# Attention and mixture-of-experts layer: the residual kept in the output, the routed results added there by the scatter

## The diff under test

The table of double rows is gone. The base is stored straight into the output's rows. The gathers fetch 1 KB rows of y alone, also for the first tiles, so no index is doubled and no gather comes in halves. The scatter carries an addition: the routed result is added to the row that lies in the output. VectorE copies the routed result out of PSUM instead of adding the base to it. Slots without a token now hold numbers beyond the tokens, each its own; the gather skips them, and the scatter writes them to spare rows (12,160 of them) that lengthen the output and are cut off at the end. The fill values come with the constants, which grow by 256 columns. SyncE loads all ten first index slots before it stores the last base; GpSimd issues eight gathers, waits for the last base and then begins to scatter. The waits on counts of stores are adapted in TensorE's, ScalarE's and VectorE's code as well.

```diff
--- before.py
+++ after.py
@@ -34,7 +34,6 @@
 BODIES = ROUTED // UNROLL
 REST = ROUTED - BODIES * UNROLL
 TABLE = EXPERTS * TOKENS + ROUTED * P
-EMPTY = TOKENS
 EXPERTS_IN = 16 * 2 * BATCH
 EPS = 1e-8
 SCALE = 1.0 / D ** 0.5
@@ -47,7 +46,9 @@
 C_BASE = C_REV + EXPERTS
 C_STEP = C_BASE + EXPERTS
 C_TOK = C_STEP + 1
-C_END = C_TOK + TILES
+C_EMPTY = C_TOK + TILES
+C_END = C_EMPTY + 2 * P
+SPARE = (EXPERTS + ROUTED) * P
 ARENA = 27 * F
 
 
@@ -55,8 +56,7 @@
                   gate_up, down, sh_gateT, sh_upT, sh_downT, consts, out):
     demod_rows = nc.dram_tensor("demod_rows", [BATCH, F], F32).ap()
     slot_table = nc.dram_tensor("slot_table", [TABLE, 1], I32).ap()
-    y_rows = nc.dram_tensor("y_rows", [TOKENS + 1, F], F32).ap()
-    rows = nc.dram_tensor("routed_rows", [TOKENS + 1, 2 * F], F32).ap()
+    y_rows = nc.dram_tensor("y_rows", [TOKENS, F], F32).ap()
 
     ctx = ExitStack()
     with ctx:
@@ -181,9 +181,8 @@
         woff = sb("woff", [1, ROUTED], I32)
 
         idx = sb("idx", [P, UNROLL], I32)
-        idx_half = sb("idx_half", [P, LEAD], I32)
         taken[0] = 0
-        gat = part(UNROLL, 2 * F)
+        gat = part(UNROLL, F)
 
         rsilu, rhid = silu, hid
         rhT = nc.alloc_sbuf_tensor_at("sb_rhT", [P, 2, KT * P], F32, offset=hid_hi_base)
@@ -244,17 +243,13 @@
             sp.dma_start(whole_up, sh_upT.rearrange("(k p) o -> p k o", p=P)).then_inc(sem("shared_in"), 16)
             sp.dma_start(whole_down, sh_downT.rearrange("(j p) o -> p j o", p=P)).then_inc(sem("shared_in"), 16)
 
-            sp.wait_ge(sem("fill_ready"), 2)
-            fill = ys[:, :, :].rearrange("p t f -> p (t f)").bitcast(I32)
+            sp.wait_ge(sem("fill_ready"), 3)
             whole = EXPERTS * TOKENS
-            for n in range(2):
+            for n, fill in enumerate((ys, base)):
                 sp.dma_start(slot_table[n * whole // 2:(n + 1) * whole // 2, :].rearrange("(p t) o -> p (t o)", p=P),
-                             fill).then_inc(sem("filled"), 16)
-            sp.dma_start(slot_table[whole:TABLE, :].rearrange("(p t) o -> p (t o)", p=P), fill[:, 0:ROUTED])\
+                             fill[:, :, :].rearrange("p t f -> p (t f)").bitcast(I32)).then_inc(sem("filled"), 16)
+            sp.dma_start(slot_table[whole:TABLE, :].rearrange("(p t) o -> p (t o)", t=P), hid[0:ROUTED, 0, 0:P].bitcast(I32))\
                 .then_inc(sem("filled"), 16)
-            sp.dma_start(rows[TOKENS:TOKENS + 1, :], base[0:1, :, :].rearrange("p t f -> p (t f)"))\
-                .then_inc(sem("filled"), 16)
-            sp.dma_start(y_rows[TOKENS:TOKENS + 1, :], base[0:1, 0, :]).then_inc(sem("filled"), 16)
 
             sp.wait_ge(sem("demod_k"), 1)
             sp.dma_start(demod_rows, dk[:, F:2 * F])\
@@ -285,14 +280,13 @@
 
             def store_base(b):
                 wait(sp, "base_ready", b + 1)
-                sp.dma_start(rows[bass.ds(b * SEQ, SEQ), F:2 * F].rearrange("(t p) f -> p t f", p=P),
+                sp.dma_start(out[bass.ds(b * SEQ, SEQ), :].rearrange("(t p) f -> p t f", p=P),
                              base[:, :, :]).then_inc(sem("base_out"), 16)
 
             def store_ys(b):
                 wait(sp, "ys_ready", BT * (b + 1))
-                for table in (rows[bass.ds(b * SEQ, SEQ), 0:F], y_rows[bass.ds(b * SEQ, SEQ), :]):
-                    sp.dma_start(table.rearrange("(t p) f -> p t f", p=P), ys[:, :, :])\
-                        .then_inc(sem("ys_out"), 16)
+                sp.dma_start(y_rows[bass.ds(b * SEQ, SEQ), :].rearrange("(t p) f -> p t f", p=P), ys[:, :, :])\
+                    .then_inc(sem("ys_out"), 16)
 
             def load_experts(b):
                 for dest, source in ((e_gu, gate_up), (e_down, down)):
@@ -330,9 +324,9 @@
             for u in range(LEAD):
                 load_slots(0, u)
             load_base(BATCH - 1)
-            store_base(BATCH - 1)
             for u in range(LEAD, UNROLL):
                 load_slots(0, u)
+            store_base(BATCH - 1)
             with sp.Fori(1, BODIES) as g:
                 for u in range(UNROLL):
                     load_slots(g, u)
@@ -342,9 +336,14 @@
 
         @block.gpsimd
         def _(pool):
-            pool.memset(ys[:, :, :].rearrange("p t f -> p (t f)").bitcast(I32), EMPTY).then_inc(sem("fill_ready"), 1)
-            pool.memset(base[0:1, :, :], 0.0).then_inc(sem("fill_ready"), 1)
             pool.memset(ones[:, :], 1.0).then_inc(sem("ones_ready"), 1)
+            pool.wait_ge(sem("consts_in"), 16)
+            empty, unused = (cst[:, C_EMPTY + n * P:C_EMPTY + (n + 1) * P] for n in range(2))
+            for n, fill in enumerate((ys, base)):
+                nc.gpsimd.tensor_scalar(fill[:, :, :].rearrange("p t (n l) -> p (t n) l", l=P).bitcast(I32),
+                                        empty.unsqueeze(1).to_broadcast([P, BT * F // P, P]),
+                                        float(n * EXPERTS // 2 * P), None, ALU.add).then_inc(sem("fill_ready"), 1)
+            nc.gpsimd.tensor_copy(hid[:, 0, 0:P].bitcast(I32), unused).then_inc(sem("fill_ready"), 1)
 
             def weight_low(n):
 
@@ -380,25 +379,14 @@
             def gather(g, u):
 
                 wait(pool, f"idx_in{u}", 16 * (g + 1))
-                pool.indirect_dma_start(gat[:, u, :], None, rows[:, :],
-                                        bass.IndirectOffsetOnAxis(idx[:, u:u + 1], 0), bounds_check=TOKENS, oob_is_err=False)\
+                pool.indirect_dma_start(gat[:, u, :], None, y_rows[:, :],
+                                        bass.IndirectOffsetOnAxis(idx[:, u:u + 1], 0), bounds_check=TOKENS - 1, oob_is_err=False)\
                     .then_inc(sem(f"gat_in{u}"), 16)
-
-            def gather_first(u):
-                pool.indirect_dma_start(gat[:, u, 0:F], None, y_rows[:, :],
-                                        bass.IndirectOffsetOnAxis(idx[:, u:u + 1], 0), bounds_check=TOKENS,
-                                        oob_is_err=False).then_inc(sem(f"gat_in{u}"), 16)
-
-            def gather_second(u):
-                pool.indirect_dma_start(gat[:, u, F:2 * F], None, rows.rearrange("r (h f) -> (r h) f", h=2),
-                                        bass.IndirectOffsetOnAxis(idx_half[:, u:u + 1], 0),
-                                        bounds_check=2 * TOKENS + 1, oob_is_err=False)\
-                    .then_inc(sem(f"late_in{u}"), 16)
 
             def scatter(g, u):
                 wait(pool, "res_ready", g * UNROLL + u + 1)
                 pool.indirect_dma_start(out, bass.IndirectOffsetOnAxis(idx[:, u:u + 1], 0),
-                                        res[:, u, :], None, bounds_check=TOKENS - 1, oob_is_err=False)\
+                                        res[:, u, :], None, bounds_check=TOKENS + SPARE - 1, oob_is_err=True, compute_op=ALU.add)\
                     .then_inc(sem(f"res_out{u}"), 16)
 
 
@@ -410,18 +398,13 @@
                 scatter(g, u)
 
 
-            pool.wait_ge(sem("filled"), 80)
-            pool.wait_ge(sem("ys_out"), 32 * BATCH)
-            for u in range(LEAD):
-                pool.wait_ge(sem(f"idx_in{u}"), 16)
-                gather_first(u)
-            nc.gpsimd.tensor_scalar(idx_half[:, :], idx[:, 0:LEAD], 2, 1, ALU.mult, ALU.add)\
-                .then_inc(sem("halves_ready"), 1)
-            pool.wait_ge(sem("halves_ready"), 1)
+            pool.wait_ge(sem("filled"), 48)
+            pool.wait_ge(sem("ys_out"), 16 * BATCH)
+            for u in range(LEAD + 1):
+                gather(0, u)
             pool.wait_ge(sem("base_out"), 16 * BATCH)
-            for u in range(LEAD):
-                gather_second(u)
-            for u in range(UNROLL):
+            scatter(0, 0)
+            for u in range(1, UNROLL):
                 step(0, u, False)
             with pool.Fori(1, last) as g:
                 for u in range(UNROLL):
@@ -1328,10 +1311,8 @@
             def result(i, u, g):
 
                 wait(dve, "rdown_done", i + 1)
-                if isinstance(i, int) and i < LEAD:
-                    dve.wait_ge(sem(f"late_in{u}"), 16)
                 wait(dve, f"res_out{u % UNROLL}", 16 * g)
-                v.tensor_tensor(res[:, u % UNROLL, :], bank[4 + u % 2][:, 0:F], gat[:, u % UNROLL, F:2 * F], ALU.add)\
+                v.tensor_copy(res[:, u % UNROLL, :], bank[4 + u % 2][:, 0:F])\
                     .then_inc(sem("res_ready"), 1)
 
             rx_low(0, 0)
@@ -1361,6 +1342,8 @@
     c[:, C_REV:C_REV + EXPERTS] = EXPERTS - np.arange(EXPERTS)
     c[:, C_BASE:C_BASE + EXPERTS] = TOKENS * np.arange(EXPERTS)
     c[:, C_STEP] = P * i
+    c[:, C_EMPTY:C_EMPTY + P] = TOKENS + P * (i[:, None] * EXPERTS // (2 * P)) + i[None, :]
+    c[:, C_EMPTY + P:C_END] = TOKENS + P * (EXPERTS + i[:, None]) + i[None, :]
     c[:, C_TOK:C_TOK + TILES] = i[:, None] + P * np.arange(TILES)[None, :]
     return c
 
@@ -1394,7 +1377,7 @@
         a = np.ascontiguousarray(data[name])
         arrays["in_" + name] = a
```

(12 more changed lines are left out.)

## What the kernel has to compute

```python
def ffn(h):                                 # h: 8192 tokens x 256
    logits = h @ router_w.T                 # 16 experts
    top_vals, top_idx = top_k(logits, 1)
    scores = sigmoid(one value at top_idx, -inf elsewhere)
    routed_in = h[None] * scores.T[:, :, None]
    gate, up = split(einsum('nth,nhf->ntf', routed_in, gate_up_proj))
    routed = einsum('ntf,nfh->nth', up * silu(gate), down_proj).sum(0)
    shared = silu(h @ shared_gate_w.T) * (h @ shared_up_w.T) @ shared_down_w.T
    return shared + routed
out = x + ffn(attention(x, cond))
```

## Where the time went without the edit

| | |
|---|---|
| time, median of 3 runs | 1165.34 us (1164.75 to 1181.24) |
| the profiled execution: time, span | 1169.43 us, 1167.6 us |
| busy share of the span: TensorE, VectorE, ScalarE, GpSimd | 95%, 75%, 47%, 22% |
| HBM read, written | 58.55 MB, 36.15 MB |
| 1000 to 1100 us (routed stage): TensorE, VectorE, ScalarE, GpSimd busy | 97.96, 84.56, 67.39, 78.00 us |
| the same stretch: granted clock, DMA share | 1.00, 0.47 |
| TensorE's waits for the gathers of the routed stage, from 880 us on | 6.6 us in 12 waits, longest 1.2 us |
| first matmul of the first routed tile, last scatter issued | 929.74 us, 1160.2 us |

### Profiler output for the unedited kernel

One profiled execution on the slowest core, in us unless ns is written; L12 is line 12 of the kernel. 1 busy time (PEld: TensorE's weight loads), 2 busy tenths in 40 slices (PEclk: granted clock), 3 DMA queues, 4 the chain that ended last, 5 costly groups with the idle time before them and its releaser, 6 DMA issues.

```text
span 1167.6 us, 49397 instructions
## 1 busy us (share of the span) xinstructions
PE 1114.2 (95%) x19051; PEld 1029.8 (88%) x19052; DVE 870.1 (75%) x2153; ACT 553.4 (47%) x1262; POOL 257.9 (22%) x249
## 2 busy tenths in 40 slices
PE   4789999999999999999999999999999899999996
PEld 3689999999999999999999999999998777788875
DVE  4567777777777777777777777777767688788884
ACT  1434444444444444444444444444443466676663
POOL 0500000000000000000000000000001377877775
PEclk9789999999999999999999999999999899999999
DMA  6012222222211222222223232112112344444441
GB/s 196 18 57 65 63 67 80 69 72 72 76 63 63 63 63 67 63 63 63 63 80 73 72 75 73 63 63 63 63 52 65 78 120 115 127 142 137 138 143 50
DMA packets 80829, 93.33 MB, mean 80 GB/s; under 512 B 21548, under 2 KB 64720, under 8 KB 80788
## 3 DMA queue, kind: packets, MB, share of 16 engines
q1 hardware_dynamic: 68516, 63.63, 19.2%
q0 software_dynamic: 12272, 29.15, 8.3%
HBM read 58.55 MB, written 36.15 MB: 81 GB/s over the span
## 4 chain that ended last, share of the span: by engine, by line
PE 76%; issue 8%; POOL 6%; DMA 5%; DVE 4%; ACT 1%; POOLq 0%; SPq 0%; DVEq 0%; ACTq 0%
PE bank L567 30%; PE bank L578 16%; PE bank L482 7%; PE bank L500 6%; PE bank L522 5%; PE bank L468 5%; POOL sb_arena L383 4%; PE bank L535 3%; PE bank L514 2%; POOL out_rows L400 2%; DMA out_rows<-sb_res,sb_idx 2%; DMA sb_idx<-slot_table 2%; PE bank L702 1%; PE bank L715 1%; DMA sb_arena<-routed_rows,sb_idx 1%
## 5 line engine op out<-in xcount | busy, mean ns | idle before, releaser
L567 PE MATMUL bank<-sb_y_hi,sb_gu_hi_w 128*128 128x256 f32 x1024 | 291.0, 284 | 2.6 <-DVE sb_y_lo L1080 1.8
L567 PE MATMUL bank<-sb_y_lo,sb_gu_hi_w 128*128 128x256 f32 x1024 | 288.3, 282 | 0.4 <-issue 0.4
L567 PE MATMUL bank<-sb_y_hi,sb_gu_lo_w 128*128 128x256 f32 x1024 | 288.0, 281 | 0.0
L371 POOL DMA_INDIRECT slot_table<-sb_tokid,sb_slot x64 | 62.3, 973 | 799.8 <-DVE sb_hid L1089 757.3
L825 ACT ACTIVATE sb_hid_hi<-sb_hid 128x256 fp32r<-128x256 f32 x256 | 106.3, 415 | 275.7 <-DVE sb_hid L1089 216.0
L567 PEld LDWEIGHTS bank<-sb_y_hi,sb_gu_hi_w 128*128 128x128 f32 x1024 | 193.3, 189 | 6.2 <-issue 1.6
L567 PEld LDWEIGHTS bank<-sb_y_hi,sb_gu_lo_w 128*128 128x128 f32 x1024 | 193.2, 189 | 0.5 <-issue 0.5
L567 PEld LDWEIGHTS bank<-sb_y_lo,sb_gu_hi_w 128*128 128x128 f32 x1024 | 193.2, 189 | 0.0
L1085 DVE SCALAR_TENSOR_TENSOR sb_silu<-sb_silu,bank 128x256 f32<-128x256 f32 x256 | 106.5, 416 | 110.8 <-ACT sb_silu L819 110.8
L578 PE MATMUL bank<-sb_down_hi,sb_hid_hi 128*128 128x256 f32 x512 | 167.7, 327 | 2.4 <-DVE sb_hid_lo L1095 1.7
L1095 DVE TENSOR_TENSOR sb_hid_lo<-sb_hid,sb_hid_hi 128x256 fp32r<-128x256 f32 x256 | 106.1, 415 | 63.0 <-ACT sb_hid_hi L825 59.9
(11 more groups left out here) (140 smaller groups left out, 2081.4 us busy)
## 6 DMA issues: line engine op xcount, KB each, us to landing
sb_arena<-in_xT SPq DMA_DIRECT2D x32, 256.0 KB, 2.8
routed_rows<-sb_ys SPq DMA_DIRECT2D x32, 256.0 KB
y_rows<-sb_ys SPq DMA_DIRECT2D x32, 256.0 KB
sb_base<-in_x SPq DMA_DIRECT2D x32, 256.0 KB, 2.8
sb_e_gu<-in_gate_up SPq DMA_DIRECT2D x32, 256.0 KB, 2.8
routed_rows<-sb_base SPq DMA_DIRECT2D x32, 256.0 KB, 2.2
sb_e_down<-in_down SPq DMA_DIRECT2D x32, 128.0 KB, 3.0
sb_arena<-demod_rows SPq DMA_DIRECT2D x31, 128.0 KB, 2.9
```

Source lines behind the costliest of these rows:

```text
L371: pool.indirect_dma_start(slot_table[:, :], bass.IndirectOffsetOnAxis(slot[:, t:t + 1], 0), tokid[:, t:t + 1], None, bounds_check=TABLE - ...
L567: last = mm(ps_gu[j % 2][:, h * F:(h + 1) * F], w[:, j // JG, k, lo:lo + P], a[:, k, :], start=(k == 0 and n == 0), stop=(k == KT - 1 and ...
```

## On the chip

The edit cost 4.6% of the run time.

The changed kernel takes 1224.83 us (median of 10 runs, 1220.8 to 1227.11) against 1170.53 us (median of 10, 1164.75 to 1183.62) for the kernel before, measured beside it: a ratio of 1.0464, 95% interval 1.0419 to 1.051. It is slower by 4.6%, more than the range of the prediction allowed.

A forecast was written before the change was run, and what follows sets the result against it. Bound: the routed stage's loop from scatter through index load to next scatter. At 3.05 us per tile, 78 tiles from 939.5 end at 1177 instead of 1160, landing 1 us later: 18 us more, 1183; predicted 1182, range 1157 to 1212.

The forecast's parts named there:

- The direction: Whole kernel: 1182 us, slower; chance of over 2% slower 0.40, within 2% 0.57, over 2% faster 0.03.
- What would be won: Ahead of the first scatter: eight gathers start it some 6 us sooner; at most 6.6 us won, 1159 us.
- The landing: Routed stage: the adding scatter's read and write land in 3.6 us against the plain scatter's 2.6.
- The loop: Routed stage: scatter, landing, index load, gather, next scatter grow from 8.1 to 9.1 us for three tiles, 3.05 per tile.
- GpSimd's own time: Routed stage: GpSimd's gather, scatter and gaps fill 2.70 us a tile; no growth of the scatter's 1.01 us was counted.

## Review

### Why the prediction was wrong

The main cause: an indirect DMA that adds keeps GpSimd busy for 1.58 us where a plain one takes 1.01, and in the routed stage GpSimd was already as full as TensorE (gather 1.08, gap 0.31, scatter 1.01, gap 0.30 make the whole 2.70 us of a tile). With the addition alone taken out of the changed kernel it took 1159.3 us instead of 1224.8; with the addition alone put into the kernel before, that one rose from about 1166 to 1212.6 us.

- *The direction.* The prediction forecast 1182 us with a range up to 1212, 1.4% slower, because of the adding scatter, and held a time within 2% of the old one for the likeliest (0.57). The kernel took 1224.8 us. That the addition costs time held, but the way by which it was to cost it was another than the real one, so the sign of the forecast is in part luck.
- *What would be won.* It said that eight gathers instead of 14 ahead of the first scatter let that start at about 939.5 us, and that at most 6.6 us of TensorE's waits could go, for 1159 us. The scatter started at 939.64 us; without the addition TensorE waited for no gather in the routed stage and the kernel took 1159.3 us. This held.
- *The landing.* It estimated 3.6 us for the adding scatter; 3.8 us were measured. This held.
- *The loop.* This is the first step that failed. The prediction turned the longer landing into time through a loop (scatter lands, indices are loaded into the same slot, gather, next scatter), said to take 8.1 us for three tiles "without slack", and so made 3.05 us a tile. The loop had slack: the 1.4 us that it put between the new indices and the gather's start were mostly GpSimd busy with another scatter (1.01 us and a gap of 0.30), which would have run anyway. In the changed kernel GpSimd hardly waits for indices behind its first gather, and with 14 slots instead of 10, which gives that loop four more tiles, it took 1228.7 us, no less. In the kernel before, the 72 gathers in that loop waited for indices for 1.3 us in all. The landing's extra 1.2 us is less than the 1.3 us of scatter and gap in that stretch, so it could be swallowed.
- *GpSimd's own time.* This step failed too, and it is the one that made the loss. The prediction saw that GpSimd's instructions fill 2.70 us, and yet, without giving a reason, left the scatter's at 1.01 us and gave the addition to the transfer alone. It was the instruction that grew, to 1.58 us, and with no slack beside it: 0.57 us a tile, about 45 us over 79 tiles.
- *The standstill.* A further 27 us or so were in no term of the sum. A gather issued while VectorE subtracts one SBUF tensor from another (128x1024, 1.23 us) stands still until that ends. Before, nearly every gather began as the subtraction ended, with 0.2 us of it or less ahead; in the changed kernel 54 of 79 began with more than 0.15 us of it ahead, and the gather takes 1.40 us on average instead of 1.07. Why the two fell out of step was not tried; it fits that TensorE, which was 98% busy before, now waits for the gathers. With the subtraction cut to 8 columns the changed kernel took 1196.3 us, 28.5 less, and its gathers 1.05 us. The Trainium skill, "SBUF — State Buffer", section "Who interferes with whom", says that a VectorE instruction with two SBUF inputs contends with a GpSimd instruction that reads SBUF. The trace agrees: the subtraction has two SBUF inputs and holds the gathers, which take their indices from SBUF, up by as much as 1.0 us, while 22 gathers and scatters that began beside a VectorE instruction with an input from PSUM kept their bare length. The trace has it in one direction only: no subtraction took more than 1.25 us. That the index read is what stands still was not tried by itself.

The terms add up. By the means of the two kernels with and without the addition, the scatter's instruction grew by 0.56 us and the gather's by 0.35, and GpSimd gave up 0.08 us a tile of waiting; that is 0.83 us, against 3.50 - 2.66 = 0.84 us from scatter to scatter. Over 78 tiles it makes the 65.5 us.

What the change saved elsewhere, 256 KB of stores in each of 32 sequences and half of each gather's bytes, bought little: with the addition taken out, the changed kernel is half a per cent below the kernel before, and that includes the earlier start of the scatters.

### What to carry to other kernels

When a transfer gets more work, ask first what it costs the engine that issues it: add up that engine's instructions and gaps over one turn of the loop, and if they fill it, each tenth of a microsecond on an instruction is a tenth on the turn. A gap in a chain counts as slack or as work only after one has looked at what else the waiting engine did in it. And two engines of which one can hold the other up may owe their peace to being in step; what changes the pace can bring up a collision that the profile before did not show.

### What the runs showed of the hardware

- An indirect scatter of 128 rows of 1 KB keeps GpSimd busy for 1.01 to 1.05 us plain and for 1.58 us adding, whether or not the rows of empty slots are written, and lands in 2.5 to 2.6 us against 3.8 to 3.9 us.
- A gather of 128 rows that no subtraction holds up keeps GpSimd for 1.02 us in the two kernels with a plain scatter and for 1.05 us in those with an adding one (medians), with rows of 1 KB and of 2 KB alike: the bytes do not count there.
- An indirect gather that began during VectorE's subtraction of two SBUF tensors, with more than 0.15 us of it ahead, ended 0.87 to 0.94 us after the subtraction did (53 of 54 in the changed kernel); the longest took 2.08 us. An adding scatter ended 1.42 to 1.50 us after it, and took up to 2.37. A subtraction that began while a gather or scatter ran took 1.22 to 1.24 us, no more than others, and did not lengthen the gather or scatter. A VectorE instruction with an input from PSUM held up neither.
- With the addition the queue that GpSimd fills had 96 more packets for each scatter of 128 rows, at the same bytes.
